# The gated eviction of the value bank ahead of the low half of the probability row, in tiles 4 to 7

### What does this kernel compute?

```python
scores = jnp.einsum('bhqd,bhkd->bhqk', q, k) / math.sqrt(D)
scores = jnp.where(causal[None, None], scores, -jnp.inf)
attn = jax.nn.softmax(scores, axis=-1)
out = jnp.einsum('bhqk,bhkd->bhqd', attn, v)
out = out.transpose(0, 2, 1, 3).reshape(B, S, H * D)
out = out * jax.nn.sigmoid(gate)
return out @ w_o.T
```

### What was edited?

In the steps from 68 on that are multiples of 4, VectorE's list has the eviction of the bank ahead of the low half of head n + 2. In step 64 and before, the order stays. The last step of this kind, 128, has no low half, so 15 evictions change places with a low half.

```diff
             for n, works in steps:
+                ends_group = n is not None and live(n - 1) and n % 4 == 0
+                if ends_group and n > 4 * HQ:
+                    gated((n - 1) // HQ, (n - 1) % HQ // 4)
                 if n is not None and live(n + LO_AHEAD):
                     split_lo(n + LO_AHEAD)
-                if n is not None and live(n - 1) and n % 4 == 0:
+                if ends_group and n <= 4 * HQ:
                     gated((n - 1) // HQ, (n - 1) % HQ // 4)
                 for work in works.get("A", ()):
                     beside_dve(work)
```

### Where does the old version spend its time?

One profiled execution on the slowest core, in us unless ns is written; L12 is line 12 of the kernel. 1 busy time (PEld: TensorE's weight loads), 2 busy tenths in 40 slices (PEclk: granted clock), 3 DMA queues, 4 the chain that ended last, 5 costly groups with the idle time before them and its releaser, 6 DMA issues.

```text
span 757.8 us, 14813 instructions
## 1 busy us (share of the span) xinstructions
PE 666.0 (88%) x5082; PEld 475.9 (63%) x5082; DVE 565.1 (75%) x1210; ACT 448.0 (59%) x1213; POOL 308.6 (41%) x395
## 2 busy tenths in 40 slices
PE   5999998998777768789989899999999999999884
PEld 4546666687335546457667567667767776777653
DVE  4687776747356885888888779888888997987633
ACT  2765552343237666775766675866868677678321
POOL 2005775600576445546455437336533732310000
PEclk9989999699988989999999999999999999999997
DMA  9202800834224544444444544665656565775600
GB/s 319 81 0 84 305 1 27 262 128 145 64 51 103 132 116 103 97 84 75 98 102 85 105 91 98 125 100 96 135 111 126 121 136 120 136 146 129 111 7 8
DMA packets 220459, 82.67 MB, mean 109 GB/s; under 512 B 197377, under 2 KB 214629, under 8 KB 220384
## 3 DMA queue, kind: packets, MB, share of 16 engines
q1 hardware_dynamic: 218464, 78.62, 44.9%
q0 software_dynamic: 768, 2.06, 0.9%
q10 hardware_dynamic: 1152, 1.05, 0.4%
HBM read 29.30 MB, written 4.19 MB: 44 GB/s over the span
## 4 chain that ended last, share of the span: by engine, by line
PE 43%; DVE 17%; issue 11%; POOL 9%; ACT 9%; DMA 8%; SPq 3%; ACTq 0%; DVEq 0%; POOLq 0%
PE psum L657 41%; DMA arena<-arena 5%; DVE arena L1624 2%; ACT arena L1183 2%; DVE arena L1633 2%; DVE arena L1682 1%; SPq L623 1%; DMA arena<-dtb 1%; ACT arena L1194 1%; POOL arena L1919 1%; DVE arena L1692 1%; DVE arena L1641 1%; DMA x<-in_x 1%; ACT arena L1244 1%; POOL arena L1793 1%
## 5 line engine op out<-in xcount | busy, mean ns | idle before, releaser
L657 PE MATMUL psum<-arena 128*128 128x128 f16 (+6 forms) x4598 | 617.5, 293 | 64.1 <-ACT arena L1183 19.2
L657 PEld LDWEIGHTS psum<-arena 128*128 128x128 f16 (+2 forms) x4598 | 420.4, 122 | 231.0 <-issue 72.8
L1194 ACT ACTIVATE arena<-arena 128x128 f16<-128x128 f32 (+7 forms) x128 | 99.5, 777 | 109.6 <-DVE arena L1629 85.3
L1633 DVE SCALAR_TENSOR_TENSOR arena<-arena 128x128 f16<-128x128 f32 (+7 forms) x128 | 114.2, 893 | 38.0 <-ACT arena L1194 36.9
L1624 DVE TENSOR_REDUCE arena<-psum 128x1 f32<-128x128 f32 (+7 forms) x128 | 94.8, 741 | 17.6 <-PE psum L657 17.5
L1183 ACT ACTIVATE arena<-psum,arena 128x128 f32<-128x128 f32 (+7 forms) x128 | 94.2, 736 | 12.8 <-DVE arena L1624 12.6
L1791 POOL TENSOR_SCALAR ln_t<-ln_mv 128x1 f32<-128x1 f32 (+1 forms) x28 | 7.6, 272 | 96.4 <-DVE ln_mv L1315 95.2
L1244 ACT ACTIVATE arena<-psum 128x128 f32<-128x128 f32 x160 | 41.6, 275 | 6.9 <-PE psum L657 6.8
L1924 POOL TENSOR_TENSOR dtb<-arena,route 128x512 f16<-128x512 f32 x21 | 24.9, 1187 | 47.4 <-ACT route L1252 47.4
L1919 POOL TENSOR_TENSOR arena<-arena 128x512 f32<-128x512 f32 x24 | 38.6, 1608 | 10.2 <-DVE arena L1682 9.7
L1793 POOL TENSOR_TENSOR arena<-arena,half_neg 128x4 f32<-128x4 f32 x40 | 41.0, 1026 | 3.3
(11 more groups left out here) (194 smaller groups left out, 815.3 us busy)
## 6 DMA issues: line engine op xcount, KB each, us to landing
arena<-in_W SPq DMA_DIRECT2D x16, 352.0 KB, 6.8
arena<-in_wqkv SPq DMA_DIRECT2D x20, 256.0 KB, 2.9
arena<-arena SPq DMA_TRANSPOSE x134, 3.2
arena<-in_W SPq DMA_DIRECT2D x8, 256.0 KB, 4.8
arena<-in_wo SPq DMA_DIRECT2D x8, 256.0 KB, 3.0
arena<-in_wmod SPq DMA_DIRECT2D x3, 512.0 KB, 5.7
arena<-in_W_in SPq DMA_DIRECT2D x1, 1156.0 KB, 9.7
x<-in_x SPq DMA_DIRECT2D x2, 512.0 KB, 5.8
```

Source lines behind the costliest of these rows:

```text
L657: return nc.tensor.matmul(out, lhsT=lhsT, rhs=rhs, start=start, stop=stop)
L1194: ac(ph[:, n % 2, 0:keys(n)], pr[:, n % 2, 0:keys(n)], ACT.Copy, scale=rinv[:, n % 4:n % 4 + 1]).then_inc(p_hi, 1)
L1633: stt(ph[:, n % 2, keys(n):2 * keys(n)], pr[:, n % 2, 0:keys(n)], rinv[:, n % 4:n % 4 + 1], ph[:, n % 2, 0:keys(n)], ALU.mult, ALU.subtrac ...
```

### How long did it take before?

| what | value |
|---|---|
| median of 3 runs | 759.44 us (758.34 to 761.36) |
| the profiled execution's own time | 759.59 us |
| its span in the trace | 757.8 us |
| TensorE matmul busy | 666.0 us (88%) |
| VectorE busy | 565.1 us (75%) |
| ScalarE busy | 448.0 us (59%) |
| chain that ended last, by engine | PE 43%, DVE 17%, issue 11%, POOL 9%, ACT 9%, DMA 8% |
| 600 to 660 us: PE, DVE, ACT busy | 58.72, 52.88, 44.40 us |

### Did it help?

Slower: a run takes 0.57% more time than it did.

The changed kernel takes 764.86 us (median of 7 runs, 761.62 to 766.82) beside 759.44 us of the kernel before (7 runs, 758.34 to 763.30): ratio 1.0057, with a 95% interval of 1.0031 to 1.0084. By the ratio it is slower by 4.3 us (0.0057 of 759.44), with an interval of 2.4 to 6.4 us; the two medians are 5.4 us apart. Forecast was 758.0 us, with 760.8 as the upper end.

The account below looks back on a forecast made before the run. TensorE was taken as the bound; waits won of 1.0 + 0.9 + 0 = 1.9 us at most, less 0.4 us coming back, left about 1.5 us of 759.4: 758.0 us predicted, range 755.5 to 760.8.

Parts of the forecast that it names:

- Nothing is removed or added: VectorE's list, 15 steps: low half and eviction trade places; eviction ends about 1.1 us earlier, low half 0.6 to 0.7 later.
- TensorE's 3.0 us of waiting for it: TensorE waits for the eviction in three places, 3.0 us in all; 1.0 and 0.9 us are won, 1.07 not kept.
- The wait of 1.07 us in step 124: Last head: this wait goes but gains 0, since TensorE waits for the transposed row until 716.20 in any case.
- 0.4 us would come back through later transpositions: A low half 0.7 us later delays its transposition and ScalarE's next high half; 0.4 us of the gain is lost.
- the forecast gain of 1.5 us: Whole kernel: at most 1.9 us won, 0.4 us of it given back, about 1.5 us stays of 759.4.
- The bound: From 600 to 660 us TensorE, busy for 58.72 of the 60 us, bounds the stretch where the change acts.
- The way to end slower: VectorE stands at the eviction, holding back a ready low half: half a microsecond in 15 steps, 7.5 us, 767 us.

### Why was the prediction wrong?

The main cause of the loss is that in six of the 15 steps the low half of the probability row (VectorE) now starts behind an add on GpSimd and is stretched by it. In the changed kernel these six took 1.52, 1.65, 1.48, 1.60, 1.79 and 1.93 us; in the kernel before they took 0.88, 1.00, 1.01, 1.14, 1.14 and 1.27 us. That is 9.97 - 6.44 = 3.5 us more for the six. Over the changed steps VectorE was busy for 3.9 us more, with the same instructions (224.87 beside 220.95 us; 4.3 us more in a second trace of the change). With the changed order kept in all 15 steps and only the add held until the low half had ended, the kernel took 761.61 us beside 764.72 us for the change on the same chip and 760.35 us for the kernel before: 3.1 of 4.4 us came back, and what is left (ratio 1.0010, 0.9982 to 1.0038) can't be told from nothing. The extra busy time as such does not explain the loss: with the add held, VectorE was still busy for 2.9 and 2.6 us more than before over these steps (two traces), since the add then stretched additions of the sparsity selection. What the hold gave back is that the six low halves took their old time. With the swap in those six steps alone the ratio was 1.0051 (1.0018 to 1.0084), and in the other nine alone 1.0021 (0.9995 to 1.0048), which leaves open whether those nine cost anything.

The Trainium skill, page "SBUF — State Buffer", section "Who interferes with whom", says that a VectorE instruction with two SBUF inputs contends with a GpSimd instruction that reads SBUF, since its second input comes through a shared read interface. The same page of the Trainium skill, section "Summary: rules for kernel authors", says that the second one to issue is blocked until the first has finished. This case's rows agree in direction and nearly in size: in step 96 the add ended at 590.32 us, full blocking would let 1.14 us of low half end at 591.46, and it ended at 591.26. The eviction, whose second input is in PSUM, took 0.68 us with the add running beside it, as it did without the add. What the runs show is the stretch and that it goes when the add is held; the read interface behind it is the account of the Trainium skill, and no run here looks at it directly.

Point by point:

- *The step that failed: "Nothing is removed or added".* The prediction took both durations from the trace before (low half about 1.1 us, eviction 0.68 us) and let them trade places. The low half's 1.14 us held only because it started 0.16 us ahead of the add on GpSimd, which paid instead (1.93 us; 1.09 us when it comes first). A duration read from a row holds for the neighbours it had. So the low half did not end 0.6 to 0.7 us later, as forecast, but in step 96 by 1.06 us (2.80 us after the start of the rotation's second half, beside 1.74 before). The term missing from the sum is the 3.5 us by which six low halves are longer.
- *The eviction would end earlier and TensorE's 3.0 us of waiting for it would go.* It did: the wait is gone from the trace between 480 and 745 us.
- *The wait of 1.07 us in step 124 would go and not be kept.* Right, and 0.3 us too mild: the 1.07 us went, and the waits for the last transposed rows grew by 1.4 us, from 2.03 to 3.41 us. The kernel with the swap in the other nine steps, step 124 among them and none stretched, has the same 3.4 us.
- *0.4 us would come back through later transpositions.* The road was right and the size was not. In the changed kernel the chain from step 96 runs through just this road: the late low half, a transposition of 5.09 us, ScalarE's high half and the low half behind it. It ends at VectorE's first read of the attention output, for which TensorE then waits 1.50 us. Over all steps the waits for that read grew by 2.5 us and those for VectorE's rotation by 1.5 us, 5.4 us with the 1.4 us above. Part of this comes from the order itself: with the add held and no low half stretched in the changed steps, the four waits are 10.7 and 11.6 us beside 10.5 before, so the 3.0 us won behind the eviction were given back at other places even then. No kernel with the swap measured faster than the kernel before (ratios 1.0000 to 1.0063), so the forecast gain of 1.5 us was seen in none; only the first measurement with the add held (0.9975 to 1.0025) leaves room for it.
- *The bound.* TensorE's busy 58.72 of 60 us was read as TensorE alone bounding the stretch. VectorE, busy for 52.88 us of the same 60, was close behind: once TensorE's wait in step 96 was taken away, the chain ran over VectorE's list and the transposition instead, and TensorE waited 1.50 us for the read of the attention output three steps later.
- *The way to end slower.* The prediction named VectorE standing at the eviction until the fourth values are in. VectorE did wait there in four steps, by 0.18 to 0.31 us each (the rest of the 5.6 us is the last eviction, which the change leaves alone). That is 1.0 us in all, and not the cause: with the add held three of the four are still there, and the loss goes.

The granted clock is a second, smaller part. The profiled run of the change has 0.91 between 480 and 500 us and 0.89 between 714 and 730 us, which cost it 3.2 us, where the one trace of the kernel before has 1.00 and 0.95. The kernel with the old order and a held add shows the same 0.91 and 0.89 at a ratio of 1.0018, so the two falls do not by themselves make the loss. Between the traces that have both, the time from step 64's eviction to step 128's is 266.7 and 266.9 us for the change, 265.7 us with the swap in the six steps alone, 264.4 us for the change with the add held and 264.7 us for the old order with it. Over all runs on one chip the mean granted clock was 0.9458 for the change, 0.9489 for the kernel before and 0.9488 with the add held. By the slope that single runs show, about 1.5 of the 4.6 us between the means go with that, and 3.1 us stay at equal clock, an estimate. Whether the longer waits of TensorE brought the lower clock, or chance did, stays open. Open too is whether the last 1.3 us between the changed order with the add held and the kernel before (761.61 and 760.35 us) are real: the interval reaches over 1.

### What carries over to other kernels?

Before two instructions of VectorE change places, look at what GpSimd starts at that moment, and at which of the two reads only SBUF: an instruction that reads two SBUF operands and runs at its usual time may owe that to starting 0.16 us ahead of a neighbour. A PSUM-reading instruction put in front of it gives the neighbour the lead. And a wait of the busiest engine is worth its full length only if the engines behind it have slack for the steps that follow; here VectorE, 88% busy beside TensorE's 98%, had too little, as the chain from step 96 shows.

### What did the runs show that was not expected?

The collision is a race won by the first, and it repeats almost to the hundredth: the six stretched low halves took 1.52 to 1.93 us in the profiled run of the change, and 1.53, 1.66, 1.48, 1.61, 1.80 and 1.93 us in a second trace, of another execution. Taking the collision away in one place brought another (an addition of the sparsity selection, 0.68 to 1.32 us), as GpSimd's add must run beside some instruction of a VectorE that is busy for 88% of the time between 600 and 660 us. Yet the kernel's time came back. That a stretch costs more on the low half, whose transposition TensorE needs, than on these additions fits the chain from step 96, but is not shown by a run of its own.

Single runs of one kernel spread by 8 to 10 us on these chips (756.85 to 766.84 us for the kernel before on one), twice the effect. Only the ratio over many interleaved runs, with the traces beside it, could tell the kernels apart.
